# A post-norm attention and FFN kernel: the first layer norm folded into the query and key weights

## The edit

The layer norm before the query and key products is folded into the weights. The weights are multiplied by gamma, and the mean of each column is taken off, so that the raw x times these weights gives the centred product; the root of the variance is applied as a scale when ScalarE evicts the product, and the row `beta @ w` is added afterwards, on GpSimd. So the normalised x, its eight transposes and their eviction are gone, and raw x alone is turned, one block ahead. The gate dots become 32 more columns of the value product. The squares are taken from the finished rows in SBUF instead of from PSUM, and summed tile by tile. The low fp16 parts of queries and keys move from GpSimd to VectorE. Queries and keys get four PSUM banks, and three of the four turned parts share bank 7. At the start, the weights are folded with two small matmul groups and a handful of VectorE operations.

```diff
--- before.py
+++ after.py
@@ -135,11 +135,14 @@
 NTAIL = HG
 
 
-PT_BANKS = (7, 0, 1, 2)
-GT_BANK = 3
+PT_BANKS = (7, 3, 7, 7)
+GT_BANK = 2
+XT_BANK = 2
+QK_BANKS = (4, 5, 0, 1)
+V_BANK = 6
 WEIGHT_LOADS = 7
 FFN_LOADS = 7
-A_CHAIN = 14
+A_CHAIN = 16
...
-        wv = sb("wv", [P, DC, D])
+        wvd = sb("wvd", [P, DC, D + 2 * H])
         wo = sb("wo", [P, DC, D])
-        wdot = sb("wdot", [P, DC, 2 * H])
...
+        rs = sb("rs", [P, 2, TB])
+        spare = xh[:, :, :].rearrange("p t n -> p (t n)")
+        crow = carve(spare, 0, [2 * D])
+        cdot = carve(spare, 2 * D, [2 * H])
+        betb = carve(spare, 2 * D + 2 * H, [DC, P])
+        mean = carve(spare, 2 * D + 2 * H + DC * P, [P])
         xnT = sb("xnT", [P, DC, BLK])
         xT = sb("xT", [P, DC, BLK])
+        xTs = (xT, xnT)
...
                 if has(k + 2, 0, NBLK):
-                    wait(sp, a_tr, 2 * (k + 1))
+                    wait(sp, a_tr, k + 1)
+                    wait(sp, a_rs, k + 1)
                     sp.dma_start(xin[:, par].rearrange("p (t d) -> p t d", t=TB), x_blk[k + 2]).then_inc(a_x[par], 16)
...
+            pool.memset(mean, 1.0 / D).then_inc(s_id, 1)
             pool.memset(v0[:, :, :, HD:], 0.0).then_inc(b_ev, 1)
 
             def a_step(k, par):
-                n, par = k - 1, 1 - par
-                if not has(n, 0, NBLK):
-                    return
-                v = vz[:, par, :, 0:D].rearrange("p t (h d) -> p t h d", d=HD)
-                wait(pool, a_gate, n + 1)
-                pool.tensor_tensor(v, v, bcast(gate[:, :, H:2 * H], HD), ALU.mult).then_inc(a_vg, 1)
-                wait(pool, a_hi, n + 1)
-                wait(pool, a_pt, NR * n)
-                pool.tensor_tensor(part[1], qk[par][:, :, :], part[0], ALU.subtract).then_inc(a_lo, 1)
-                hi, lo = v_parts(par)
-                wait(pool, a_vhi, n + 1)
-                pool.tensor_tensor(lo, v[:, 0], hi, ALU.subtract).then_inc(a_vh, 1)
+                n, other = k - 1, 1 - par
+
+                def add_row(t):
+                    if has(k, 0, NBLK):
+                        wait(pool, a_ev, TB * k + t + 1)
+                        q = qk[par][:, t]
+                        pool.tensor_tensor(q, q, crow, ALU.add).then_inc(a_qc, 1)
+
+                v = vz[:, other, :, 0:D].rearrange("p t (h d) -> p t h d", d=HD)
+                if isinstance(k, int) and k == 0:
+                    pool.wait_ge(s_crow, 1)
+                add_row(0)
+                add_row(1)
+                if has(n, 0, NBLK):
+                    wait(pool, a_gate, n + 1)
+                    pool.tensor_tensor(v, v, bcast(gate[:, :, H:2 * H], HD), ALU.mult).then_inc(a_vg, 1)
+                add_row(2)
+                if has(n, 0, NBLK):
+                    hi, lo = v_parts(other)
+                    wait(pool, a_vhi, n + 1)
+                    pool.tensor_tensor(lo, v[:, 0], hi, ALU.subtract).then_inc(a_vh, 1)
+                add_row(3)
 
...
+            def turn_x(k, par):
+                wait(act, a_tr, k + 1)
+                wait(act, a_qkv, TB * (k - 1))
+                act.copy(xTs[par][:, :, :], ps[:, XT_BANK:XT_BANK + 2, :]).then_inc(a_xT, 1)
+
             def a_step(k, par):
                 n, m = k - 1, k - 2
 
@@ -775,35 +807,45 @@
                     if has(k, 0, NBLK):
                         wait(act, a_qkv, TB * k + t + 1)
                         if t == 0:
+                            wait(act, a_rs, k + 1)
+                            wait(act, a_lo, k - 1)
                             wait(act, a_vh, k - 1)
                             wait(act, a_outv, 16 * NG * (k - 1))
-                            wait(act, a_ss, k)
-                        b = 4 + t % 2
-                        act.copy(qk[par][:, t], ps[:, b, :])
-                        act.activation(sq[:, t], ps[:, b, :], ACT.Square)
-                        act.copy(vz[:, par, t], ps[:, 6, 0:D + 2 * H]).then_inc(a_ev, 1)
-
-                if has(k, 0, NBLK):
-                    wait(act, a_tr, 2 * (k + 1))
-                    wait(act, a_qkv, TB * k)
-                    act.copy(xT[:, :, :], ps[:, 2:4, :]).then_inc(a_xT, 1)
+                        act.activation(qk[par][:, t], ps[:, QK_BANKS[t], :], ACT.Identity, scale=rs[:, par, t:t + 1])
+                        act.copy(vz[:, par, t], ps[:, V_BANK, 0:D + 2 * H]).then_inc(a_ev, 1)
+
+                def square(b, t, p):
+
+                    if has(b, 0, NBLK):
+                        wait(act, a_qc, TB * b + t + 1)
+                        wait(act, a_ss, TB * (b - 1) + t + 1)
+                        act.activation(sq[:, t], qk[p][:, t], ACT.Square).then_inc(a_sq, 1)
+
                 parts(0)
+                square(n, TB - 1, 1 - par)
                 tile(0)
                 if has(m, 0, NBLK):
                     wait(act, a_gt, m + 1)
                     wait(act, a_outg, 16 * m)
                     act.copy(gT[:, :], ps[0:H, GT_BANK, :]).then_inc(a_gT, 1)
                 parts(1)
+                square(k, 0, par)
                 tile(1)
                 if has(n, 0, NBLK - 1):
                     gate_sigmoid(n)
+                square(k, 1, par)
+                if has(n, 0, NBLK - 1):
                     high_part(n, 1 - par)
                 tile(2)
+                if has(k + 1, 0, NBLK):
+                    turn_x(k + 1, 1 - par)
                 parts(3)
-                tile(3)
                 if has(n, 0, NBLK - 1):
                     values_high(n, 1 - par)
-
+                square(k, 2, par)
+                tile(3)
+
+            turn_x(0, 0)
             a_steps(act.Fori, a_step)
...
+            def sum_squares(n, t):
+
+                wait(dve, a_sq, TB * n + t + 1)
+                dve.tensor_reduce(sm[:, 0, 2 * H * t:2 * H * (t + 1)], sq[:, t].rearrange("p (n d) -> p n d", d=HD),
+                                  AX_X, ALU.add).then_inc(a_ss, 1)
+
             def inverse_roots(k, par, n):
 
                 K, N = has(k, 0, NBLK), has(n, 0, NBLK)
@@ -921,9 +969,7 @@
                         ins = dve.bn_stats(st[:, t, :], xin[:, par, t * D:(t + 1) * D])
                     d = mark(ins)
                 if N:
-                    wait(dve, a_ev, TB * (n + 1))
-                    dve.tensor_reduce(sm[:, 0, 0:NS], sq.rearrange("p t (n d) -> p (t n) d", d=HD), AX_X, ALU.add)\
-                       .then_inc(a_ss, 1)
+                    sum_squares(n, TB - 1)
...
-            def norm_x(k, par):
-
-                for t in range(TB):
-                    ins = dve.tensor_scalar(xh[:, t, :], xin[:, par, t * D:(t + 1) * D], mv[:, t, 0:1],
-                                            sm[:, 1, NS + t:NS + t + 1], ALU.subtract, ALU.mult)
-                ins.then_inc(a_xh, 1)
+            def keep_root(k, par):
+
+                dve.tensor_copy(rs[:, par, :], sm[:, 1, NS:]).then_inc(a_rs, 1)
 
             def a_step(k, par):
                 n, m, other = k - 1, k - 2, 1 - par
-                if has(k, 0, NBLK):
-                    wait(dve, a_tr, 2 * k + 1)
-                    wait(dve, a_qkv, TB * k)
-                    for c in range(DC):
-                        ins = dve.tensor_scalar(xnT[:, c, :], ps[:, c, :], gam[:, c:c + 1], bet[:, c:c + 1],
-                                                ALU.mult, ALU.add)
-                    ins.then_inc(a_xnT, 1)
                 if has(n, 0, NBLK) or has(k + 1, 0, NBLK):
                     inverse_roots(k + 1, other, n)
                 if has(n, 0, NBLK):
                     y = sm[:, 1, 0:NS]
-                    dve.tensor_tensor(sm[:, 4, 0:NS].rearrange("p (t n) -> p t n", t=TB), vz[:, other, :, D:],
-                                      y.rearrange("p (t n) -> p t n", t=TB), ALU.mult).then_inc(a_z, 1)
+                    z3 = sm[:, 4, 0:NS].rearrange("p (t n) -> p t n", t=TB)
+                    wait(dve, a_ev, TB * (n + 1))
+                    after(dve.tensor_tensor(z3, vz[:, other, :, D:], bcast(rs[:, other, :], 2 * H), ALU.mult))
+                    after(dve.tensor_tensor(z3, z3, cdot.unsqueeze(1).to_broadcast([P, TB, 2 * H]), ALU.add))
+                    dve.tensor_tensor(z3, z3, y.rearrange("p (t n) -> p t n", t=TB), ALU.mult).then_inc(a_z, 1)
+                if has(k + 1, 0, NBLK):
+                    keep_root(k + 1, other)
+                if has(n, 0, NBLK):
                     q3 = qk[other][:, :, :].rearrange("p t (n d) -> p (t n) d", d=HD)
                     dve.tensor_tensor(q3, q3, bcast(y, HD), ALU.mult).then_inc(a_qn, 1)
-                if has(k + 1, 0, NBLK):
-                    norm_x(k + 1, other)
 
                 def parts(r):
 
@@ -982,17 +1022,40 @@
                     wait(dve, a_gt, n)
                     dve.tensor_scalar(gate.rearrange("p t n -> p (t n)"), sm[:, 5, 0:NS], 0.75, 0.25,
                                       ALU.mult, ALU.add).then_inc(a_gate, 1)
+                    wait(dve, a_hi, n + 1)
+                    wait(dve, a_pt, NR * n)
```

(138 more changed lines are left out.)

## The computation

```python
x_norm = layernorm(x, gamma, beta)              # x: 2 x 4096 x 256
q, k = heads(x_norm @ w_q), heads(x_norm @ w_k) # 16 heads of 16
v = heads(x @ w_v)
q, k = q / |q|, k / |k|                         # l2 norm of each head's row
resonance = 0.5 + 0.5 * tanh((q k^T - 0.27) * 15)
gate_q = 0.25 + 0.75 * sigmoid(q . g_q);  gate_k = 0.25 + 0.75 * sigmoid(k . g_k)
fused = (resonance * gate_q[:, None] * gate_k[None, :]) @ v
x = layernorm(x + fused @ w_o + b_o)
x = layernorm(x + fp4_ffn(x))                   # fp4 quantised SwiGLU, 256 -> 704 -> 256
```

## Baseline

| | |
|---|---|
| time, median of 3 runs | 4176.03 us (4173.9 to 4179.85) |
| the profiled execution: its own time, its span | 4177.97 us, 4176.1 us |
| busy over the span: TensorE, VectorE, ScalarE, GpSimd | 96%, 69%, 95%, 7% |
| busy in the 30 us from 110 to 140 us (first stage): TensorE, VectorE, ScalarE, GpSimd | 28.75, 21.49, 21.36, 13.20 us |
| granted TensorE clock in that stretch | 1.00 |
| the chain of waits over the whole span | ScalarE 75% (L822, the sigmoid of the second stage, 73%), TensorE 17%, VectorE 5% |

### Profiler output for the unedited kernel

The page is one execution under the profiler, slowest core; times in us unless marked ns, Lnnn a source line. Parts: engine busy times, 40 slices in busy tenths (PEclk is TensorE's granted clock), DMA queues, the critical chain, the costliest instruction groups (busy, mean ns, idle before and its releaser), DMA issues.

```text
span 4176.1 us, 86960 instructions
## 1 busy us (share of the span) xinstructions
PE 4000.1 (96%) x36280; PEld 1421.6 (34%) x36280; DVE 2894.3 (69%) x4614; ACT 3967.2 (95%) x3287; POOL 280.9 (7%) x196
## 2 busy tenths in 40 slices
PE   8989999999999999999999999999999999999997
PEld 5652223333333333333333333333333333333334
DVE  6765057777777777777777777777777777777777
ACT  5669999999999999999999999999999999999993
POOL 2330000000000000000000000000000000000001
PEclk9999999999999999999999999999999999999998
DMA  4465343444344443443344434443344434443441
GB/s 125 133 149 88 69 81 76 88 75 85 80 78 81 85 80 79 84 82 82 77 86 78 84 80 83 77 84 82 80 82 83 82 77 86 79 83 77 87 77 36
DMA packets 285759, 350.79 MB, mean 84 GB/s; under 512 B 117312, under 2 KB 218560, under 8 KB 268736
## 3 DMA queue, kind: packets, MB, share of 16 engines
q1 hardware_dynamic: 285376, 345.37, 40.8%
HBM read 292.24 MB, written 52.95 MB: 83 GB/s over the span
## 4 chain that ended last, share of the span: by engine, by line
ACT 75%; PE 17%; DVE 5%; issue 3%; DMA 0%; SPq 0%; POOL 0%; POOLq 0%; ACTq 0%; DVEq 0%
ACT room L822 73%; PE ps L1440 8%; PE ps L1425 5%; PE ps L1451 1%; ACT vz L834 1%; DVE room L967 1%; PE ps L1381 0%; DVE xnT L957 0%; DVE st L921 0%; PE ps L1373 0%; DVE sm L892 0%; DVE sm L891 0%; DVE sm L893 0%; PE ps L1392 0%; PE ps L1376 0%
## 5 line engine op out<-in xcount | busy, mean ns | idle before, releaser
L822 ACT ACTIVATE room<-ps 128x1024 f32<-128x1024 f32 (+1 forms) x2816 | 3726.9, 1428 | 36.7 <-PE ps L1425 16.7
L1440 PE MATMUL ps<-room,vt 128*16 128x256 f32 (+1 forms) x20000 | 1641.2, 436 | 0.9 <-issue 0.9
L1425 PE MATMUL ps<-qs,room 64*128 64x512 f16 x8198 | 1359.3, 384 | 126.3 <-ACT room L822 108.4
L1068 DVE CAST r_hi<-room 128x2048 f16<-128x2048 f32 x420 | 516.0, 1229 | 432.6 <-ACT room L822 426.5
L1425 PEld LDWEIGHTS ps<-qs,room 64*128 64x128 f16 x8198 | 293.2, 93 | 1349.5 <-ACT room L822 969.1
L1440 PEld LDWEIGHTS ps<-room,vt 128*16 128x16 f32 x20000 | 447.6, 96 | 807.0 <-issue 622.6
L1070 DVE TENSOR_TENSOR xnT<-room,r_hi 128x2048 f16<-128x2048 f32 x210 | 482.7, 2299 | 7.2
L1070 DVE TENSOR_TENSOR xT<-room,r_hi 128x2048 f16<-128x2048 f32 x210 | 481.5, 2293 | 7.2
L1477 PE MATMUL ps<-wguT,m_xqT 128*128 128x352 f32 x960 | 348.2, 485 | 0.0
L707 POOL TENSOR_TENSOR m_x<-m_x,bo 128x256 f32<-128x256 f32 x60 | 109.5, 1826 | 3539.0 <-DMA m_x<-in_L_attn_x_dram 3539.0
L1477 PEld LDWEIGHTS ps<-wguT,m_xqT 128*128 128x128 f32 x960 | 162.6, 189 | 117.0 <-issue 66.2
(11 more groups left out here) (187 smaller groups left out, 2658.8 us busy)
## 6 DMA issues: line engine op xcount, KB each, us to landing
room<-k_parts SPq DMA_DIRECT2D x520, 256.0 KB, 4.5
vt<-v_gated SPq DMA_DIRECT2D x260, 256.0 KB, 2.7
qs<-q_parts SPq DMA_DIRECT2D x520, 32.0 KB, 3.9
gqb<-q_gates SPq DMA_DIRECT2D x256, 64.0 KB, 2.2
fused_t<-fs SPq DMA_DIRECT2D x512, 32.0 KB, 1.7
vht<-v_parts SPq DMA_DIRECT2D x65, 224.0 KB, 2.5
room<-in_L_attn_x_dram SPq DMA_DIRECT2D x16, 512.0 KB, 4.6
v_gated<-vz SPq DMA_DIRECT2D x64, 128.0 KB, 2.2
```

Of the source, the lines that this page charges most:

```text
L822: act.activation(res[:, c, o:o + m, :], ps[:, o:o + m, :], ACT.Sigmoid, scale=2 * SHARP / QK_UP ** 2, bias=-2 * SHARP * THRESH).then_inc(b ...
L1068: dve.tensor_copy(r_hi[:, c % 2], r).then_inc(b_hi, 1)
L1425: ins = pe.matmul(ps[:, BANK[n % 2] + i, :], ks[o:o + HROWS, par, h // 2, kt * P:(kt + 1) * P], qs[o:o + HROWS, par, h // 2, :], start=Tru ...
L1440: ins = pe.matmul(ps[32 * h:32 * h + w, SUM_BANK, cols], v, r, start=at == 0, stop=at == KT - 1, skip_group_check=True)
```

## Forecast, written ahead of the run

The first-stage engine loop was taken to bound the change: a step of about 16.2 instead of 17.39 us gives 17 us over 14 full steps, less about 4 us for folding, so 13 us remain: 4163 us, range 4143 to 4179.

## Timing with the edit

Change in run time: +1.0%.

| | before | after |
|---|---|---|
| median time | 4176.62 us | 4219.98 us |
| ratio, 95% interval | | 1.0102 (1.0085 to 1.012) |
| span of the profiled execution | 4176.1 us | 4218.2 us |
| first head-norm multiply (L967, now L1009) starts at | 37.38 us | 45.02 us |
| sixteenth starts at | 294.02 us | 335.69 us |

The kernel became 1.0% slower. The 42.1 us between the two spans lie in the first stage: 7.6 us before the first multiply, 34.0 us in the fifteen steps (290.67 instead of 256.64 us), and 2.1 us from the last multiply to the first sigmoid; the rest of the kernel is 1.7 us shorter.

A forecast was written before the change was run, and what follows sets the result against it.

The forecast's parts named there:

- loop: First-stage step of 17.39 us, set by a loop through the engines from head-norm multiply to head-norm multiply; about 16.2 us afterwards.
- two legs: First-stage loop: cast to sum of squares, 8.0 instead of 8.57 us; from there to the multiply's end, 7.8 instead of 8.66.
- second leg: Sum of squares to end of next multiply: 1.7 us back from the sum, 0.8 us added by small passes, leaving 7.8.
- The low part on VectorE: First-stage step: VectorE takes over a low part of about 2.3 us.
- The row add on GpSimd: First leg of the first-stage loop: the last tile's row add, about 1.0 us, then its square, 0.6 us.
- a full VectorE: First-stage step: VectorE, with the low part, is nearly full at some 14.3 us a step.
- The rival: First stage: row adds and low parts hold each other up; 17.8 us step, about 4186 us; slower had chance 0.12.
- Its other half: First stage, the slower ending's alternative: ScalarE waits in order behind each row add; same 17.8 us step, about 4186 us.
- Folding the weights: At the kernel's start: folding costs about 4 us, taken off the 17 us gained in the steps.

## Review

### Why the prediction was wrong

**The main cause.** The kernel became 43.4 us slower, mostly because the row adds on GpSimd and VectorE's instructions hold each other up. With the row adds alone taken out of the changed kernel it took 4157.71 us, 62 us less.

**What was right.** The prediction took the step for a loop that runs through the head-norm multiply, the fp16 cast, the evictions, the sum of squares and the root, and put its two legs after the change at 8.0 and 7.8 us, with a row add of about 1.0 us in the first. With the row adds taken out, the two legs measured 7.79 us (cast to last sum of squares) and 7.81 us (from there to the end of the multiply), the step 15.76 us instead of 17.39, and the whole kernel was 0.5% faster than before. So the second leg was priced well. The first was not: with GpSimd clearing a tile in place of each row add, which kept the hop, it took 8.53 to 8.79 us, 0.5 to 0.8 us more than the 8.0. The low part on VectorE, put at 2.3 us, took 2.80 us beside GpSimd's gate multiply, and 2.29 us in a run in which that multiply was over before it began.

**The step that failed.** The row add on GpSimd was priced at about 1.0 us, by half of a gate multiply of 1.93 us that ran undisturbed, and VectorE's root chain (the small instructions that turn the sums of squares into inverse roots) at its undisturbed durations. In the changed kernel the two engines shut each other out. Two row adds of each step fall into the root chain, and each holds one small instruction until GpSimd is done: 1.23 instead of 0.17 us, and 1.37 instead of 0.30 us, which makes 2.13 us on the loop. A third row add falls beside the low part, is itself held until VectorE is done, takes 3.01 instead of 1.27 us, and leaves ScalarE waiting 0.99 us for its square. The last one leaves ScalarE waiting 0.55 us as a plain hop, less than the 1.0 us that was allowed for it. That is 3.67 us; a step without the row adds is 15.76 us and the real one 19.61 us, a difference of 3.85 us, against the 1.63 us a step that the rest of the change saves.

**That it is the shutting out, and not the hop or a full VectorE,** is shown by four runs. Additions of the same width that touched nothing of the loop, and for which no other engine waited, still lengthened the step from 15.76 to 17.33 us, by as much as the two held instructions grew (0.71 and 0.88 us); the leg from the cast to the last sum of squares stayed at 7.78 us. A hop of the same length in which GpSimd only cleared a tile left the two-input instructions of VectorE at 0.30 us, and cost 0.7 to 1.0 us as a hop. The low parts taken off VectorE nearly whole brought the step only from 19.61 to between 18.4 and 18.6 us. And short additions in place of wide ones left VectorE's root chain free, but were held up themselves by its 2.28 us multiply (five of them took 3.55 instead of 1.32 us), with steps of 18.18 and 18.47 us; that run alone does not tell the hop from the shutting out.

The Trainium skill, "SBUF — State Buffer", section "Who interferes with whom", describes an exclusive lock on a port pair that VectorE and GpSimd share, taken by VectorE instructions with two SBUF inputs, against a GpSimd instruction that reads SBUF, and by those in a two-port mode; reductions and one-input instructions outside that mode are exempt. This case's traces agree: the two-input instruction was held beside an addition (1.37 us) and not beside a clearing (0.30 us), a scalar operation with one input, a kind that the section counts among those that can enter a two-port mode, was held beside both (1.23 and 1.36 us), and the statistics, at 1.40 us for four, kept their duration beside a row add. That the scalar operations ran in such a mode, no run here shows.

**The rival was named, but too small.** The prediction's slower ending was that row adds and low parts hold each other up, with a step of 17.8 us, 4186 us in all, and 0.12 as the chance. It had the pair in the wrong place: the low part against one row add is only about 1 us; the larger share, 2.13 us, is the row adds of the next block against the root chain. Its other half, ScalarE waiting behind the row adds, measured 0.99 and 0.55 us a step.

**Why the rows of before did not show it.** GpSimd's longest instruction in the kernel before, the low part of 4.09 us, ran beside the eviction of the normalised x, which has one input and that from PSUM, and beside the statistics. It was over before the root chain began, and GpSimd, after one more instruction of 0.68 us, idled 10.8 us, until after the multiply:

```profile
182.38 4.09 POOL L696 TENSOR_TENSOR room<-room 128x2048 f16<-128x2048 f32 x1
...
197.87 1.93 POOL L693 TENSOR_TENSOR vz<-vz,gate 128x1024 f32<-128x1024 f32 x1 [10.78 <-ACT room L756]
```

The longest of the chain's second products (L892 before, L934 after) was 298 ns, and the low part took 4.06 to 4.09 us in all its sixteen places. In that order of the work the two engines were kept apart; the change put GpSimd's work after each eviction, and so into the chain.

**The start.** Folding the weights was put at 4 us, with no row behind it. The first eviction came at 25.22 instead of 18.23 us, 7.0 us later. The two matmul groups of the fold took 3.78 us each, where the same number and width of matmuls took 1.94 us later on, and VectorE waited for both; the first product group after them took 3.75 us, and 1.95 us in the run without row adds, where the first eviction came at 23.66 us. Why they were slow there stays open, since the granted clock is shown as 1.00 from 9 to 26 us. At the first multiply the loss is 7.6 us, and only 2.4 us without the row adds (39.77 instead of 37.38 us); of the 5.3 us between the two, 1.6 lie before the first eviction and 3.7 behind it, where the row adds are.

**TensorE's clock is not the main cause.** From 110 to 200 us the granted clock was 1.00 before, the level of 2.4 GHz throughout, and 0.92 after, a mix of that and 1.2 GHz; TensorE now idles 3.7 us in a step, ahead of the fourth turned part. But the step with a slow matmul group (3.55 us) took 19.61 us, and the next one, where all four groups took 1.94 us, 19.63 us. Where the slow stretch went on into the value product (1.95 instead of 1.24 us), the step took 19.85 us, 0.2 us more.

### What to carry to other kernels

Before work moves to GpSimd, lay the intended times beside VectorE's and ask which VectorE instructions would run at once with it. Those with two SBUF inputs, beside additions on GpSimd, and one-input scalar operations, beside additions and clearings, were each held here until the GpSimd instruction was done: an addition of 1.27 us in the root chain cost up to 1.07 us. In a profile, look for it in durations and not in waits: the same line with 0.17 us in one place and 1.23 in another, ending together with an instruction of the other engine. An undisturbed duration from a kernel whose order keeps the two apart says nothing about what they take together, and the wait for the hop itself (0.55 us here) is the smaller part of the price.

### What the runs showed of the hardware that I had not expected

A VectorE instruction of four elements per partition is held about as long as one of 132: 0.17 us became 1.23 us, and 0.30 became 1.37 us. The exclusion works both ways, and where the two starts lay well apart, the one that started second was held: a 128x512 addition on GpSimd, 1.27 us alone, took 3.01 us behind a low part, and the low part, 2.29 us alone, took 2.80 us behind GpSimd's gate multiply. And what GpSimd does decides whom it holds: a clearing of 1400 columns took 1.26 us and let VectorE's two-input instructions pass at 0.30 us, while a one-input scalar operation went from 0.23 to 1.36 us beside it.
